# Mixing products on 128 rows, z rows tile by tile on GpSimd, no products of ones

**Trace summary.** The page is one execution under the profiler, slowest core; times in us unless marked ns, Lnnn a source line. Parts: engine busy times, 40 slices in busy tenths (PEclk is TensorE's granted clock), DMA queues, the critical chain, the costliest instruction groups (busy, mean ns, idle before and its releaser), DMA issues.

```text
span 388.0 us, 9591 instructions
## 1 busy us (share of the span) xinstructions
PE 376.9 (97%) x3183; PEld 331.3 (85%) x3183; DVE 276.4 (71%) x937; ACT 121.1 (31%) x379; POOL 41.7 (11%) x114
## 2 busy tenths in 40 slices
PE   8999899999999999999999999999999999998986
PEld 7999778888898888888988888889888888887674
DVE  6678997666776676667767767677677666776754
ACT  5266432322333223223332232233322322222211
POOL 2636720000000000000000000000000000000000
PEclk9999999999999999999999999999999999999999
DMA  6765647667777656677776656767766566676631
GB/s 216 256 182 122 161 134 194 175 154 183 162 190 182 141 149 168 153 182 162 190 179 139 157 160 155 187 162 190 180 136 160 160 159 155 139 175 156 164 80 54
DMA packets 71018, 63.05 MB, mean 163 GB/s; under 512 B 4030, under 2 KB 53502, under 8 KB 70872
## 3 DMA queue, kind: packets, MB, share of 16 engines
q1 hardware_dynamic: 70998, 62.82, 64.7%
q10 hardware_dynamic: 2, 0.00, 0.0%
HBM read 45.75 MB, written 16.91 MB: 162 GB/s over the span
## 4 chain that ended last, share of the span: by engine, by line
PE 89%; DVE 5%; DMA 3%; issue 1%; ACT 1%; SPq 1%; DVEq 0%; ACTq 0%
PE p_chy L996 14%; PE p_chy L1002 14%; PE p_chy L997 14%; PE p_u L996 9%; PE p_u L997 8%; PE p_u L1002 8%; PE p_chy L1141 8%; PE p_t L1153 3%; PE p_y L996 2%; PE p_y L1002 2%; PE p_y L997 2%; DMA win<-x_scratch 1%; DMA w_sb<-in_w 1%; PE p_y L1125 1%; PE p_chy L1077 1%
## 5 line engine op out<-in xcount | busy, mean ns | idle before, releaser
L996 PE MATMUL p_u<-w_hi,xt_hi 128*128 128x256 f32 (+1 forms) x256 | 70.5, 302 | 0.8 <-DVE w_lo L729 0.5
L997 PE MATMUL p_u<-w_lo,xt_hi 128*128 128x256 f32 (+1 forms) x256 | 68.1, 292 | 0.0
L835 DVE STREAM_TRANSPOSE c<-p_chy 128x512 f32<-128x512 f32 x32 | 22.9, 716 | 54.2 <-PE p_chy L1141 54.2
L544 ACT CAST u_hi<-p_u 128x256 fp32r<-128x256 f32 x64 | 24.9, 389 | 106.0 <-PE p_u L1002 106.0
L996 PEld LDWEIGHTS p_u<-w_hi,xt_hi 128*128 128x128 f32 x256 | 49.3, 192 | 1.5 <-issue 1.5
L593 ACT CAST g1t_hi<-p_t 112x256 fp32r<-112x256 f32 x32 | 11.9, 373 | 120.7 <-PE p_t L1153 120.7
L997 PEld LDWEIGHTS p_u<-w_lo,xt_hi 128*128 128x128 f32 x256 | 49.4, 193 | 0.0
L996 PE MATMUL p_chy<-w_hi,c_hi 128*128 128x512 f32 x124 | 49.3, 397 | 0.0
L997 PE MATMUL p_chy<-w_lo,c_hi 128*128 128x512 f32 x124 | 48.8, 394 | 0.0
L1002 PE MATMUL p_u<-w_hi,xt_lo 128*128 128x256 f32 (+1 forms) x256 | 43.0, 290 | 0.0
L1002 PEld LDWEIGHTS p_u<-w_hi,xt_lo 128*128 128x128 f32 x256 | 36.6, 190 | 0.0
(11 more groups left out here) (166 smaller groups left out, 761.9 us busy)
## 6 DMA issues: line engine op xcount, KB each, us to landing
win<-x_scratch SPq DMA_DIRECT2D x96, 256.0 KB, 4.4
x_scratch<-x SPq DMA_DIRECT2D x32, 260.0 KB, 2.1
xt_sb<-in_xt SPq DMA_DIRECT2D x32, 256.0 KB, 5.1
x_sb<-in_x SPq DMA_DIRECT2D x32, 256.0 KB, 5.1
out<-y_sb SPq DMA_DIRECT2D x32, 256.0 KB, 4.3
w_sb<-in_w SPq DMA_DIRECT2D x4, 256.0 KB, 4.9
w_sb<-in_w SPq DMA_DIRECT2D x1, 1024.0 KB, 5.9
a_sb<-in_a SPq DMA_DIRECT2D x1, 504.0 KB, 7.0
```

The lines of the kernel that those rows point to most:

```text
L544: nc.scalar.copy(u_hi[:, t.mod(4), cols], p_u[:, banks]).then_inc(u_hi_done[half], 1)
L835: V.transpose(c1[:], p_cv).then_inc(c1_tr, 1)
L996: mm(psum, lhs_hi, rhs_hi, start=start and n == 0, stop=False)
L997: mm(psum, lhs_hi, rhs_lo, start=False, stop=False)
```

**Timings so far.**

| what | us |
|---|---|
| median of three runs (lowest, highest) | 389.9 (389.09, 390.74) |
| the profiled execution: its time, its span | 389.76, 388.0 |
| busy: PE, PEld, DVE, ACT, POOL | 376.9, 331.3, 276.4, 121.1, 41.7 |
| 20 to 25 us: PE, DVE busy of 5.00 | 5.00, 2.79 |
| 25 to 30 us: PE, DVE busy of 5.00 | 5.00, 4.83 |
| 40 to 50 us: PE, DVE busy of 10.00 | 8.78, 9.60 |
| 50 to 60 us: PE, DVE busy of 10.00 | 9.33, 8.98 |
| 100 to 110 us: PE, DVE, POOL busy of 10.00 | 10.00, 7.07, 0.48 |

**Task.**

```python
# layer 0
h = gelu(embedding @ W0 + b0); h = gelu(h @ W1 + b1)
att = softmax(h @ W2 + b2)                        # (128, 8)
agg_w = einsum('bk,koi->boi', att, weight)        # a 32x32 mixing matrix per batch
agg_b = att @ bias_k                              # (128, 32)
c0 = einsum('boi,bih->boh', agg_w, x) + agg_b[:, :, None]
y = c0 @ W_base.T + b_base
z = c0 @ A[active].T                              # 4 experts, rank 8
logits = (c0 @ router_W.T + router_b)[active]
alpha = softmax(log(prior + EPS) + logits)
x = x + y + 2 * (z * alpha) @ B[active]
# layer 1
c1 = grouped_conv(x, 9 taps, 4 groups) + (c @ c_weight.T) + fside
base = c1 @ base_W.T; logits = c1 @ gate_W.T      # 28 experts
top 2 of logits, softmax; h = c1 @ lora_A.T, gated
out = x + base + 2 * h @ lora_B
```

**Change tried.**

- `kw_sb` and `att_t` have 128 rows in place of 8. GpSimd zeroes them; kw is loaded into the first 8 rows after that, behind the loads of w0 and of the rows. The mixing products run over all 128 rows; those for beta0 still over 8.
- All 23 products of ones (`keep_busy` and the first five) go.
- `z_add` has two slots, and GpSimd computes a tile's row of it one step ahead, every step; VectorE computes none.
- beta5 is made later on VectorE, behind rs0; the low part of a0 ahead of that of the second xt. ScalarE instead of GpSimd fills the batch rows of `win`'s second slot.
- GpSimd copies all 16 blocks of the rest of `mix` in step 1, not 8 in step 1 and 8 in step 2. In step 1 it makes the low part of b1 in four pieces.
- In step 2 VectorE makes the low part of c1 ahead of the second half of w1's.

```diff
-        kw_sb = sb("kw_sb", [MK, CH * CH + CH])
+        kw_sb = sb("kw_sb", [P, CH * CH + CH])
...
-        att_t = sb("att_t", [MK, BATCH])
+        att_t = sb("att_t", [P, BATCH])
...
-            sp.dma_start(kw_sb[:], kw).then_inc(ld_kw, 16)
             load_xt(0)
             for c in W0_ORDER:
                 load_w0(c)
             sp.dma_start(rows_sb[:], rows_a.rearrange("p (c e n) -> p c e n", c=HC, e=E0)).then_inc(ld_rows_a, 16)
+            sp.wait_ge(kw_zeroed, 1)
+            sp.dma_start(kw_sb[0:MK], kw).then_inc(ld_kw, 16)
...
+            pool.memset(kw_sb[:], 0.0).then_inc(kw_zeroed, 1)
+            pool.memset(att_t[:], 0.0).then_inc(att_t_zeroed, 1)
...
-            pool.tensor_copy(win[KIM:KC, 1].rearrange("k (b g) q -> k b (g q)", g=GROUPS),
-                             ident[KIM:KC, KIM:KC].unsqueeze(2).to_broadcast([BT, BT, GROUPS * NQ])).then_inc(batch_rows_done, 1)
...
-            def z_rows_rest():
...
+            def z_row(t):
+
+                after(pool, z0_done, t, -2)
+                pool.tensor_tensor(z_add[:, t.mod(2)], rs0[:], beta0[:, t.n(), :].to_broadcast([P, Z0N]), ALU.mult).then_inc(z_mul_done, 1)
+                after(pool, z_mul_done, t)
+                logits = z_add[:, t.mod(2)].rearrange("p (s n) -> p s n", n=ZS)[:, :, R]
+                pool.tensor_tensor(logits, logits, vrow[:], ALU.add).then_inc(z_add_done, 1)
+                after(pool, z_add_done, t)
...
                     pool.tensor_copy(g0s[:, 3 * L0N:K0], beta5[:, s.n(), :]).then_inc(g0_beta_done, 1)
+                    after(pool, g0_beta_done, s)
+                    if (s + 1).live():
+                        z_row(s + 1)
                     if at(s, 1):
...
-                    if at(s, 1) or at(s, 2):
-                        pool.wait_ge(g0_beta_done, s.c + 1)
-                        for n in range(2 * s.c - 2, 2 * s.c):
+                        for n in range(BT):
...
-                    pool.tensor_tensor(b1_lo[:], b1_sb[:], b1_hi[:].bitcast(f32), ALU.subtract).then_inc(b1_lo_done, 1)
+                    for n in range(BT):
+                        a, cols = n // 2, slice(n % 2 * NY, (n % 2 + 1) * NY)
+                        pool.tensor_tensor(b1_lo[:, a, cols], b1_sb[:, a, cols], b1_hi[:, a, cols].bitcast(f32), ALU.subtract).then_inc(b1_lo_done, 1)
...
+            act.wait_ge(ident_done, 1)
+            nc.scalar.copy(win[KIM:KC, 1].rearrange("k (b g) q -> k b (g q)", g=GROUPS),
+                           ident[KIM:KC, KIM:KC].unsqueeze(2).to_broadcast([BT, BT, GROUPS * NQ])).then_inc(batch_rows_done, 1)
...
-            xt_low(second)
+            V.tensor_copy(beta0[:, :, 0], p_beta0).then_inc(beta0_done, 1)
             dve.wait_ge(a0_hi_done, 1)
             V.tensor_tensor(w0_lo[:, :, 0:Z0N], a0[:], w0_hi[:, :, 0:Z0N].bitcast(f32), ALU.subtract).then_inc(a0_lo_done, 1)
+            xt_low(second)
...
-            z_rows(FIRST, 1)
+            dve.wait_ge(beta0_done, 1)
+            V.tensor_copy(beta5[:, :, 0].bitcast(f32r), beta0[:, :, 0]).then_inc(beta5_hi, 1)
...
                     c1_transposed(s + -LAG)
+                    c1_low(s + -LAG)
                     w1_low(1)
-                    c1_low(s + -LAG)
...
-            for _ in range(5):
-                mm(p_u[:, 0:P], ones[:], ones[:], start=True, stop=True)
...
-            keep_busy(4)
...
-            keep_busy(4)
...
-            keep_busy(6)
...
-            keep_busy(4)
...
-                last = mm(p_beta0[by_batch[b]], kw_sb[:, CH * CH:CH * CH + CH],
-                          att_t[:].rearrange("k (t b) -> k b t", b=BT)[:, b, :], start=True, stop=True)
+                last = mm(p_beta0[by_batch[b]], kw_sb[0:MK, CH * CH:CH * CH + CH],
+                          att_t[0:MK].rearrange("k (t b) -> k b t", b=BT)[:, b, :], start=True, stop=True)
```

More of the change, by code:

```diff
@@ L165, in build @@
         att = sb("att", [P, MK])
-        att_t = sb("att_t", [MK, BATCH])
-        beta0 = sb("beta0", [P, NT])
+        att_t = sb("att_t", [P, BATCH])
+        beta0 = sb("beta0", [P, NT, 1])
         beta1 = sb("beta1", [P, CH])
@@ L176, in build @@
         vrow = sb("vrow", [P, ACT0])
-        z_add = sb("z_add", [P, NT, Z0N])
+        z_add = sb("z_add", [P, 2, Z0N])
         x_sb = sb("x_sb", [P, 4, D])
@@ L265, in build @@
         beta5_ones, beta5_hi, beta5_lo, beta5_done = sem("beta5_ones"), sem("beta5_hi"), sem("beta5_lo"), sem("beta5_done")
-        eps_done, z_rest_mul, z_rest_done = sem("eps_done"), sem("z_rest_mul"), sem("z_rest_done")
+        eps_done, kw_zeroed, att_t_zeroed = sem("eps_done"), sem("kw_zeroed"), sem("att_t_zeroed")
         rsw0b_done = sem("rsw0b_done")
@@ L458, in _ @@
                 pool.tensor_copy(vact[:, k:k + 1], vall[:, bass.ds(experts[k], 1)]).then_inc(vact_done, 1)
[L459 to L462, removed]
-            pool.tensor_copy(win[KIM:KC, 1].rearrange("k (b g) q -> k b (g q)", g=GROUPS),
-                             ident[KIM:KC, KIM:KC].unsqueeze(2).to_broadcast([BT, BT, GROUPS * NQ])).then_inc(batch_rows_done, 1)
-            pool.wait_ge(batch_rows_done, 1)
-            zero_mix(range(3, NT // UNROLL))
-            def z_rows_rest():
[L470 to L480, removed]
+            zero_mix(range(3, NT // UNROLL))
+            def z_row(t):
[5 more added lines that the diff above has]
+                after(pool, z_add_done, t)
+            pool.wait_ge(beta0_done, 1)
+            pool.wait_ge(rs0_done, 1)
+            pool.wait_ge(vrow_done, 1)
+            z_row(Tile(None, 0))
             def step(s):
@@ L497, in step @@
                                 pool.wait_ge(mix_rest_done, n * BT + b + 1)
-                if at(s, 0):
-                    z_rows_rest()
                 if s.live():
@@ L502, in step @@
                         pool.wait_ge(beta1_moved, 16 * BT)
-                    if at(s, 1) or at(s, 2):
-                        pool.wait_ge(mix_rest_done, MIX_REST // 2 * s.c)
                     after(pool, g0_beta_done, s)
@@ L512, in step @@
                     pool.wait_ge(wc_beta_done, 2)
-                    pool.tensor_tensor(b1_lo[:], b1_sb[:], b1_hi[:].bitcast(f32), ALU.subtract).then_inc(b1_lo_done, 1)
-                    pool.wait_ge(b1_lo_done, 1)
+                    for n in range(BT):
+                        a, cols = n // 2, slice(n % 2 * NY, (n % 2 + 1) * NY)
+                        pool.tensor_tensor(b1_lo[:, a, cols], b1_sb[:, a, cols], b1_hi[:, a, cols].bitcast(f32), ALU.subtract).then_inc(b1_lo_done, 1)
+                        pool.wait_ge(b1_lo_done, n + 1)
             steps(pool, step, 0, NT + 1, 3, 6)
@@ L750, in w1_low @@
                                 ALU.subtract).then_inc(w1_lo_done, 1)
[L752 to L760, removed]
             after_dma(dve, xt_loaded, first)
@@ L782, in _ @@
             dve.wait_ge(att_t_mm, 1)
-            V.tensor_copy(att_t[:], p_att).then_inc(att_t_done, 1)
+            dve.wait_ge(att_t_zeroed, 1)
+            V.tensor_copy(att_t[0:MK], p_att).then_inc(att_t_done, 1)
             dve.wait_ge(w0_hi_act, 2)
@@ L807, in _ @@
             V.tensor_copy(rs0[:], p_rs0).then_inc(rs0_done, 1)
-            dve.wait_ge(rs0_done, 1)
-            dve.wait_ge(vrow_done, 1)
-            z_rows(FIRST, 1)
+            dve.wait_ge(beta0_done, 1)
+            V.tensor_copy(beta5[:, :, 0].bitcast(f32r), beta0[:, :, 0]).then_inc(beta5_hi, 1)
+            dve.wait_ge(beta5_hi, 1)
+            V.tensor_tensor(beta5[:, :, 1], beta0[:, :, 0], beta5[:, :, 0], ALU.subtract).then_inc(beta5_lo, 1)
+            dve.wait_ge(beta5_lo, 1)
+            dve.wait_ge(beta5_ones, 1)
+            V.tensor_copy(beta5[:, :, 2], beta5[:, :, 0]).then_inc(beta5_done, 1)
             u_low(second, "b")
@@ L850, in z0_logits @@
                     after(dve, z0_mm, v)
-                    if at(v, 0):
-                        dve.wait_ge(z_add_done, 1)
-                    V.tensor_tensor(z0[:], p_z0, z_add[:, v.n(), :], ALU.add).then_inc(z0_done, 1)
+                    after(dve, z_add_done, v)
+                    V.tensor_tensor(z0[:], p_z0, z_add[:, v.mod(2), :], ALU.add).then_inc(z0_done, 1)
                     after(dve, z0_done, v)
@@ L983, in step @@
                     mix_low(s + 2)
-                    dve.wait_ge(z_rest_done, 1)
             dve.wait_ge(x1_padded, 2)
@@ L1083, in _ @@
             pe.wait_ge(beta0_done, 1)
+            pe.wait_ge(ones_r_done, 1)
             column_sums(p_rsw0["b"], P, w0_hi[:, :, cols], w0_lo[:, :, cols]).then_inc(rsw0_mm, 1)
@@ L1264, in step @@
                 if at(s, 2):
-                    pe.wait_ge(b1_lo_done, 1)
+                    pe.wait_ge(b1_lo_done, BT)
             steps(pe, step, 0, NT + 1, 3, 6)
```

**Estimate beforehand.** The prediction took TensorE, busy 97% of the span, to bound the kernel. Its sum: 389.9 - 2.1 (clock) - 0.6 (products of ones) - 0.2 (VectorE) = 387.0 us, range 385.2 to 389.5.

**Effect.** The kernel now needs 0.71% less time.

The changed kernel takes 387.12 us (median of 10 runs, 386.09 to 388.39); the kernel before takes 389.82 us beside it (10 runs, 389.09 to 390.74). The ratio is 0.9929, with a 95% interval of 0.9913 to 0.9945: 2.7 us faster. The profiled execution took 386.09 us, the shortest of the ten, with a span of 384.2 us against 388.0 us. So the two traces differ by 3.8 us where the medians differ by 2.7.

A forecast was written before the change was run, and what follows sets the result against it.

The forecast's parts named there:

- main term: Opening: with 128 rows in the mixing products, TensorE's clock rises at 15 to 18 us; 2.1 us gained (1.3 to 2.7).
- eight-row products: Opening: mixing products over eight rows stood between the products of ones and the stretch that raised the pace; no separate size.
- The products of ones: Opening: 0.75 us of them hold back att's transpose; without them the mixing products start about 0.6 us earlier.
- The moved work in steps 1 and 2: All sixteen copies of the rest of mix run in one step, which moves contention; counted as zero.
- z rows: VectorE loses the z rows, whose 16-column addition took 1.76 us beside GpSimd's product; makes room, 0.2 us for VectorE.
- VectorE's crowded stretch: VectorE nearly fills 25 to 52 us and ends the chain there, so the gain must pass through it.
- The rival, contention in every tile: Every tile: 64 short GpSimd operations hold VectorE, TensorE waits 0.15 us a tile, 4.8 us, about 394 us; slower 0.08.
- likely one: Steady stretch: two small GpSimd operations a tile delay a VectorE with 30% idle; zero to 0.5 us in all.

**Why the prediction was right.**

The prediction was 387.0 us, 385.2 to 389.5, from 389.9; 387.12 us was measured. The total is right, and so is the mechanism of its main term. Two of the smaller terms were mis-sized, one too high and one too low, and that they made up for each other is luck.

**The cause of the gain is the rise of TensorE's pace inside the mixing products, which the 128 rows bring.** The prediction expected the rise at 15 to 18 us instead of 20.9 and 2.1 us of gain from it. It came at about 14.4 us. The traces of eight kernels show what moves it. With 128 rows (five kernels, with and without the products of ones, in the old order and the new) the clock's record starts at full clock at 14.5 to 15.7 us, a 256-column product behind the mixing products takes 0.12 us, and the stretch from the start of the mixing products to the end of the column sums 8.1 to 8.5 us. With 8 rows (three kernels) that product takes 0.21 us, the record starts at 19.8 to 21.4 us, 4.0 to 5.2 us behind the mixing products, and the stretch is 10.6 to 11.1 us long. That is 2.1 to 3.1 us between any two of them. With nothing but the eight rows put back, in one line, the changed kernel took 388.89 us: a ratio to the kernel before of 0.9973 in place of 0.9929, 1.7 us. The kernel before with the padding alone (and kw's load moved, as padding needs) took 387.68 us, ratio 0.9930: 2.7 us by the ratio, 2.3 by the medians, of which some 0.3 us belong to the load. So the term, 2.1 us, was about right in size: the two traces show 2.8, and the medians of the two tests lie on both sides of it. The step that eight-row products keep the engine busy without bringing the higher pace was right, and the added rows hold only zeros.

The Trainium skill, page "TensorE: Matmul & The Clock Gate", section "Part 1: The HAM clock gate", says that the default state is throttled and that activity releases it, and also that the moment differs between runs of one kernel. The first agrees with these traces, in which every kernel starts at 0.21 us for 256 columns and ends at 0.12. For the second only one execution of each kernel has a trace, so no run here shows it. So it stays open why the two traced executions of the changed kernel, with 128 rows and with 8, lie 3.6 us apart and the medians 1.8; when w0 lands accounts for 0.5 of it.

**The products of ones were sized at 0.6 us and are worth 0.3 us of the start.** They only keep TensorE busy. The prediction took the 0.75 us of them ahead of the transpose of att for time on the path, and expected the mixing products 0.6 us earlier. They did start 0.58 us earlier, but by two causes of about equal size. One was put at nothing: with kw's load moved behind them, the loads of w0 are issued 0.33 us earlier, and the first lands 0.28 us earlier. The other is the products of ones: from VectorE's first work on w0 to the mixing products it is 5.53 us in the three kernels that have them and 5.23 to 5.28 us in four of the five that have not. The step that failed is that taking 0.75 us of work off TensorE moves what stands behind it by as much as VectorE had waited. The next waits were right there: TensorE then waited 0.34 us for att itself and 0.45 us for VectorE's low part of w0 ahead of its third chunk. In the time it does not show: with all 23 products back the changed kernel took 387.23 us in place of 387.12 (0.9926 against 0.9929), which neither shows nor excludes 0.3 us. Left out of the kernel before alone, the products of ones made it slower, 391.63 us (ratio 1.0033). In its trace the loss is not in the opening, which is 0.75 us shorter, but in two waits for win behind slow stores, 1.4 and 2.8 us, each followed by a fall of the granted clock (0.57 over 50 to 54 us). Why the median is longer by 1.6 us stays open.

**The moved work in steps 1 and 2 was counted as zero and is worth about 1 us.** The prediction gave 0.2 us to VectorE for the z rows it loses, and nothing for the new orders. With the old order put back the changed kernel took 388.06 us: 1.4 us more by the ratios (0.9964 against 0.9929), 0.9 by the medians, 1.0 in the traces, in the crowded stretch from the end of the column sums at about 20 us to tile 2's transpose of c1 at about 60, in which VectorE is hardly ever idle. Against the kernel before, to which the prediction's sum refers, the stretch is 0.55 us shorter (39.25 against 39.80). VectorE ends the chain between 33 and 48 us (before, from 36.6 to 52 us; the prediction had it from 25 us on, but up to 34 us the chain is TensorE's). There, in the old order, its 128x1024 subtraction for w1 met GpSimd's for b1 and took 2.90 us; it took 1.31 us in the new order and 1.21 us where GpSimd was idle. The rows for this were at hand in the kernel before, the two halves of w1 in its chain of waits, and were left unread:

```profile
39.13 0.92 DVE w_lo L749
...
41.82 2.67 DVE w_lo L749
```

GpSimd's copies of mix, which no longer stand beside VectorE's small operations of step 2, look worth about as much as this meeting (0.6 and 0.8 us in the traces, with 0.4 lost ahead of them); no run separates the two. The Trainium skill, page "SBUF — State Buffer", section "SBUF: two separate sides", says that the port pair VectorE and GpSimd share is an exclusive lock held for the whole instruction. The trace agrees: VectorE's subtraction ended 1.1 us after GpSimd's, about its own undisturbed length.

**That the gain must pass through VectorE's crowded stretch was right, and it passed whole.** The stretch from the end of the column sums to tile 2's transpose of c1 took 39.2 us in all three kernels with the new order, whether the rise was early or late, and 39.8 to 41.7 us in the five others.

**The rival, contention in every tile, did not come.** The prediction priced 64 short GpSimd operations at up to 4.8 us in its worst case and at zero to 0.5 us in its likely one. From tile 2's transpose to the end it is 325.0 us after and 324.8 before, 0.2 us in all. TensorE is busy 280.0 of 280.0 us between 60 and 340 us in both, and VectorE's 29% of idle time takes the delay up.

The parts do not add up in the ratios: the padding alone takes off 0.70%, all the rest without it 0.27%, and the two together 0.71%. With intervals of about 0.16 to 0.2% on each side of every ratio, the missing 0.26% may be chance or a real overlap. The padded kernel's trace has one slow store of x1 that cost it 0.9 us, so it doesn't decide.

**What to carry to other kernels.**

Where TensorE's pace is low at the start, look at the real products that stand ahead of the rise and at how many rows they have. Here the pace rose 4.8 us behind sixteen halves of eight-row products; with zero rows added it rose inside them, 6.5 us earlier, and the products took no longer. 23 products of ones showed no gain in the changed kernel. Before giving time to work taken off an engine, look for the wait that stands next in line: here 0.75 us of work taken off gave 0.3. Look also at what the change does to the order of the first loads (0.3 us here, from one small load moved). And in a crowded stretch look for long instructions of VectorE and GpSimd that meet; the order of that work was worth about 1 us.

**What was unexpected of the hardware.**

- Products over 8 rows and over 128 take the same time at the same pace (both start every 0.21 us at the low level), but only those over 128 were followed at once by the high pace, although 120 of the rows are zeros.
- The granted clock of the profile reads 1.00 in every stretch of the opening, also where the products show 1.2 GHz (0.21 us for 256 columns). Its record starts only at the first rise, 20.98 us into the span before and 14.50 us after. The pace ahead of that has to be read from the products.
- A store of 260 KB landed after 2.1 us in the median of the kernel before, and after 3.9 to 4.3 us in a few places of two variants. In one execution two such stores made TensorE wait 1.4 and 2.8 us, and its granted clock fell to the lower level behind each wait, at which a convolution took 1.94 us in place of 1.01.
